# Attention over 4096 memory slots on one core: exponentials in pieces of 2048 columns instead of 1024

## The chip, the cores and the metric

The kernel runs on one core of a Trainium2 chip, in one launch. The metric is the time of that launch in microseconds on the device; the median of the runs is compared. All arrays are fp32 in HBM; the core has TensorE (PE), VectorE (DVE), ScalarE (ACT), GpSimd (POOL) and SyncE (SP), which issues the DMAs.

## The reference

32 x 256 = 8192 tokens of width 128 pass through an attention over a fixed memory of 4096 slots, and then through a four-layer feed-forward part with 512 hidden columns; each is followed by a residual and a layer norm. Only the attention's output is used.

```python
q = hidden @ Wq.T + bq                                  # 8192 x 128
scores = q @ memory_keys.T / sqrt(128)                  # 8192 x 4096
probs = softmax(scores)
x = layernorm(x + (probs @ memory_values) @ Wo.T + bo)
h = silu(x @ w1.T * s1) * (x @ w2.T * s2)
h = gelu(h @ h1.T * s_h1);  h = gelu(h @ h2.T * s_h2)
x = layernorm(x + h @ w3.T * s3)
```

## The kernel before

Every fp32 product is made of a high part (rounded to fp32r) and a low part (what the rounding left). So each product takes two or three matmuls.

The attention (`attention`, from line 76) works on PAIRS = 32 pairs of token tiles of 128 tokens. It runs in frames, `frame(f, ...)`: each engine has its own frame function, all written out by hand, and the frames are passed through by `frames` (line 164). A frame has STEPS = 16 steps t. The rows below speak of these pieces of work:

- TensorE (L390 to L429): in step t of frame f it scores 512 columns of one tile of pair f (L408 to L410, three matmuls; the first eight steps are tile 0, the others tile 1), and then multiplies two chunks of probabilities of an earlier pair by the values (L424 and L426, twice), which is step s of that pair, s = t, pair f - 2. It waits for GpSimd's `split` there (L417). At t = 8 it also projects the next pair's q (L385, L398).
- VectorE (L351 to L377): for each j = 0 to 7 it moves 1024 scores from PSUM to `rows` with their maximum (L362); after four of them it finds the row maximum and the bias of the exponential (L366, L368). Behind each move it transposes, in 32 x 32 blocks, a piece whose exponentials are done (L331, `turn_piece`). A move of pair f must wait until the same piece of pair f - 1 has been sent (L361).
- SyncE (L200 to L231): `exchange` sends each turned piece of 1024 columns from `rows` to `slot_p` in four DMAs (L211), 32 a frame. Before the first piece of pair p it waits until GpSimd has finished pair p - 2 (L209, `split`). At j = 3 it stores a result (L228) and at j = 6 it loads tokens (L179).
- ScalarE (L292 to L311): in each step it copies 512 columns of `slot_p` to `pT` as the high part (`high_part`, L290), called H0 to H15 here by the step t in which it stands. H14 and H15 are s = 0 and 1 of a pair, H0 is s = 2, H1 is s = 3 and so on to H13, s = 15. H14 waits until all eight pieces of its pair have landed (L288). At t = 8 it writes the high part of q (L265). After the copy of each even step it takes the exponential of 1024 columns in place in `rows` (`exp_piece`, L281), with the sum of each row into `den`; called E0, E2, ... to E14 here. E0 to E6 are tile 1 of pair f - 1, E8 to E14 tile 0 of pair f. They wait for the bias of their tile. At t = 1 a part of a finished result is copied (L311).
- GpSimd (L245 to L252): in each step it subtracts the high part from the probabilities (L251), the low part of `pT`. TensorE's step s needs it.

`pT` is a ring of 8 steps. The feed-forward part (`ffn`, L434) runs after the attention over blocks of 512 tokens; at its start VectorE adds up the parts of each row's sum (L672).

Of the kernel before, what the change touches and what calls it, by code (L numbers as in the profile page):

```python
# [19 lines left out]
FP32 = mybir.dt.float32  # L20
# [4 lines left out]
AX = mybir.AxisListType  # L25

P = 128
TOKENS = 32 * 256
SLOTS = 4096
# [7 lines left out]
STEPS = 2 * SLOTS // SC  # L37
PIECE = 1024
PIECES = SLOTS // PIECE
T_LAG = 14  # L40
PV_LAG = 16
RING = 8
# [33 lines left out]
def attention(nc, xT, wqT, bq, kT, v, weights, o_dram, o_stored, den, keys, rows, low_max):  # L76
# [3 lines left out]
    with ctx:  # L80
# [38 lines left out]
        scored, bias_ready, exped = map(sem, ("scored", "bias_ready", "exped"))  # L119
# [14 lines left out]
        def row_piece(tile, k):  # L134
            return rows[:, tile * SLOTS + k * PIECE:tile * SLOTS + (k + 1) * PIECE]
# [123 lines left out]
        @block_ctx.scalar  # L259
        def _(act):  # L260
            def q_high_part(p, par):

                act.wait_ge(q_projected, p + 1)
                at_least(act, scored, 8 * p - 8)
                nc.scalar.activation(q_buf[:, par, 0, :], q_ps[:, 0:2 * P], ACT.Identity,  # L265
                                     bias=bq_col[:, :]).then_inc(q_high, 1)


            act.wait_ge(spare_ready, 1)
            nc.scalar.activation(table_spare[:, :], table_spare[:, :], ACT.Exp).then_inc(spare_ready, 1)  # L270
            act.wait_ge(bq_loaded, 16)
            q_high_part(0, 0)
            for n in range(PIECES):
                act.wait_ge(k_loaded[n], 16)
                nc.scalar.activation(piece(k_hi, n), piece(k_raw, n), ACT.Copy).then_inc(k_high, 1)

            def exp_piece(p, tile, k):

                act.wait_ge(bias_ready, 2 * p + tile + 1)
                s = row_piece(tile, k)  # L280
                nc.scalar.activation(s, s, ACT.Exp, bias=bias[:, tile:tile + 1], scale=SCALE,  # L281
                                     accum_out=den[:, bass.ds((2 * p + tile) * PIECES + k, 1)]).then_inc(exped, 1)

            def high_part(p, pp, s):

                if s == 0:
                    for n in range(2 * PIECES):
                        act.wait_ge(sent[n // PIECES][n % PIECES], 16 * GROUPS * (p + 1))  # L288
                at_least(act, pv_done, 16 * p + s - RING + 1)
                nc.scalar.activation(halves(s % RING, 0), slots_first(pp, s), ACT.Copy).then_inc(highed, 1)  # L290

            def frame(f, par):  # L292
                for t in range(STEPS):
                    p, s = part_step(f, t, T_LAG)
                    if valid(p, PAIRS):
                        high_part(p, 1 - par if t >= T_LAG else par, s)
                    if t == 8 and valid(f + 1, PAIRS):
                        q_high_part(f + 1, 1 - par)
                    if t % 2 == 0:
                        tile, k = (1, t // 2) if t < 8 else (0, (t - 8) // 2)  # L300
                        if valid(f - tile, PAIRS):
                            exp_piece(f - tile, tile, k)
                    if is_step(f, 0) and t in (4, 5, 6, 7):
                        n = t - 4
                        for g in range(GROUPS):
                            act.wait_ge(v_loaded[g], 16)
                        nc.scalar.activation(piece(v_hi_flat, n), piece(v_raw, n), ACT.Copy).then_inc(v_high, 1)
                    if t == 1 and valid(f - 3, PAIRS):
                        act.wait_ge(pv_done, 16 * f - 32)
                        at_least(act, o_ready, f - 3)  # L310
                        nc.scalar.activation(o_tmp[:, :], o_ps[:, 1 - par, 2 * P:], ACT.Copy).then_inc(o_half, 1)  # L311

            frames(act, frame)

        @block_ctx.vector
        def _(dve):
            def q_low_part(p, par):

                dve.wait_ge(q_high, p + 1)
                nc.vector.scalar_tensor_tensor(out=q_buf[:, par, 1, :], in0=q_ps[:, 0:2 * P],  # L320
                                               scalar=bq_col[:, :], in1=q_buf[:, par, 0, :].bitcast(FP32),
                                               op0=ALU.add, op1=ALU.subtract).then_inc(q_split, 1)

            q_low_part(0, 0)
            for n in range(0, PIECES, 2):
                k_low_part(dve, nc.vector, n)

            def turn_piece(p, tile, k):

                dve.wait_ge(exped, 8 * p + 4 * tile + k + 1)  # L330
                nc.vector.transpose(row_piece(tile, k), row_piece(tile, k)).then_inc(turned, 1)  # L331

            def find_low_weights():

                dve.wait_ge(w_loaded, 16 * len(weights))
                dve.wait_ge(scored, 8 * PAIRS)
                nc.vector.tensor_copy(keys[:, 0:W_COLS], w_raw[:, :]).then_inc(w_high, 1)
                dve.wait_ge(w_high, 1)
                room = 2 * SLOTS - W_COLS
                for n, at in enumerate(range(0, W_COLS, room)):  # L340
                    cols = min(room, W_COLS - at)
                    left = keys[:, W_COLS:W_COLS + cols]
                    at_least(dve, w_maxed, n)
                    nc.vector.tensor_tensor(left, w_raw[:, at:at + cols], keys[:, at:at + cols].bitcast(FP32),
                                            ALU.subtract).then_inc(w_low, 1)
                    dve.wait_ge(w_low, n + 1)
                    nc.vector.reduce_max(low_parts[:, n:n + 1], left.bitcast(FP32), AX.X, apply_absolute_value=True).then_inc(w_maxed, 1)
                dve.wait_ge(w_maxed, 3)
                nc.vector.reduce_max(low_parts[:, 3:4], low_parts[:, 0:3], AX.X).then_inc(w_maxed, 1)

            def frame(f, par):  # L351
                for j in range(2 * PIECES):
                    tile, k = divmod(j, PIECES)
                    before = turned_piece(f, j)
                    if j == PIECES and valid(f + 1, PAIRS):
                        q_low_part(f + 1, 1 - par)
                    if valid(f, PAIRS):

                        dve.wait_ge(scored, 8 * f + j + 1)
                        if not is_step(f, 0):  # L360
                            dve.wait_ge(sent[tile][k], 16 * GROUPS * f)  # L361
                        nc.vector.tensor_scalar(row_piece(tile, k), s_ps[:, j % 2, :], 1.0, None,  # L362
                                                ALU.mult, ALU.max, accum_out=part_max[:, tile, k:k + 1]).then_inc(scores_moved, 1)
                    if valid(f, PAIRS) and k == PIECES - 1:
                        dve.wait_ge(scores_moved, 8 * f + j + 1)
                        nc.vector.reduce_max(row_max[:, tile:tile + 1], part_max[:, tile, :], AX.X).then_inc(row_maxed, 1)  # L366
                        dve.wait_ge(row_maxed, 2 * f + tile + 1)
                        nc.vector.tensor_scalar(bias[:, tile:tile + 1], row_max[:, tile:tile + 1], -SCALE, None,  # L368
                                                ALU.mult).then_inc(bias_ready, 1)
                    if valid(before[0], PAIRS):  # L370
                        turn_piece(*before)
                    if is_step(f, PAIRS) and j == 5:
                        find_low_weights()
                    if j == 1 and valid(f - 3, PAIRS):
                        dve.wait_ge(o_half, f - 2)
                        at_least(dve, o_stored, 16 * (f - 3))
                        nc.vector.tensor_tensor(o_sum[:, :], o_ps[:, 1 - par, 0:2 * P], o_tmp[:, :], ALU.add).then_inc(o_ready, 1)  # L377

            frames(dve, frame)
# [54 lines left out]
def ffn(nc, x_rows, woT, bo, scale_cols, o_dram, o_stored, den, keys, rows, low_max, out_rows):  # L434

    ctx = ExitStack()
    with ctx:
# [15 lines left out]
        den_sum = sb("den_sum", [P, TOKENS // P], FP32)  # L453
# [215 lines left out]

        @block_ctx.vector  # L670
        def _(dve):
            nc.vector.reduce_sum(den_sum[:, :], den[:, :].rearrange("p (t k) -> p t k", k=PIECES), AX.X).then_inc(rden_ready, 1)  # L672
            dve.wait_ge(rden_ready, 1)
            nc.vector.reciprocal(rden[:, :], den_sum[:, :]).then_inc(rden_ready, 1)
            dve.wait_ge(wo_high, 1)
# [212 lines left out]
def program(nc, t, out):  # L888

    o_dram = nc.dram_tensor("o_scratch", (P, TOKENS), FP32).ap()  # L890
    with (
        nc.sbuf_tensor("den", [P, PIECES * TOKENS // P], FP32) as den,
        nc.sbuf_tensor("keys", [P, 2 * SLOTS], FP32R) as keys,
        nc.sbuf_tensor("rows", [P, 2 * SLOTS], FP32) as rows,
        nc.sbuf_tensor("low_max", [P, 1], FP32) as low_max,
# [34 lines left out]
```

## Time and profile before

| | |
|---|---|
| median of 3 runs | 1205.12 us (1204.24 to 1205.73) |
| the profiled execution | 1209.24 us |
| its span, first to last instruction | 1207.4 us |
| mean granted clock of TensorE | 0.972 |
| busy: PE / PE weight loads | 1126.3 us (93%) / 919.2 us (76%) |
| busy: DVE / ACT / POOL | 976.5 us (81%) / 899.4 us (74%) / 734.1 us (61%) |
| DMA queue, share of 16 engines | 57.3% |

The attention takes the first 805 us or so, the feed-forward part the rest. Busy time of TensorE is modelled and its matmuls overlap, so its share doesn't show a stall of some tenths of a microsecond; the start of one matmul to the start of the next does. Register, branch and semaphore instructions are not busy time. In the views in order of time each line gives the start, the duration, the engine, the line of the kernel, and in square brackets the idle time before it with what ended it; merged lines carry a count.

### The profile page before, as it was taken

The page shows a single profiled execution, that of the slowest core. Times are in us where ns is not written, and L with a number is a line of the kernel's source. Part 1 is how long each engine was busy: PE and PEld are TensorE (multiplying, and loading weights), DVE is VectorE, ACT ScalarE, POOL GpSimd, SP SyncE. Part 2 cuts the span into 40 slices and gives each one's busy share as a digit, 9 for nine tenths or more (in the row PEclk, how much of TensorE's full clock was granted, in tenths as well). Part 3 has the DMA queues.
Part 4 walks back from the last instruction along what each step waited for, and adds up shares of the span by engine and source line. Part 5 has one row for each costly group of instructions (what it writes and reads, how often), then busy time and mean ns, then how long its engine had stood idle before and what let it go on. Part 6 is the DMA issues. An engine that isn't in the chain of part 4 may idle for free. (4 is left out here: it accounts for less than half of the span.)

```text
span 1207.4 us, 20221 instructions
## 1 busy us (share of the span) xinstructions
PE 1126.3 (93%) x5376; PEld 919.2 (76%) x5376; DVE 976.5 (81%) x1774; ACT 899.4 (74%) x1579; POOL 734.1 (61%) x608
## 2 busy tenths in 40 slices
PE   4699999999999999999999999745999999999996
PEld 2488788888888888888888887424788888888885
DVE  3888888889888888888888888265678888888875
ACT  4577788878778778778787877613888888888883
POOL 3288889889889889888888888862012112112110
PEclk8899999999999999999999999976999999999998
DMA  7778888888888888888888888811000101101000
GB/s 150 176 164 196 193 189 194 199 189 193 199 188 193 198 189 196 198 191 191 198 193 189 198 187 188 221 31 55 18 27 27 52 26 30 48 26 36 25 10 27
DMA packets 85506, 162.96 MB, mean 135 GB/s; under 512 B 19296, under 2 KB 48864, under 8 KB 85472
## 3 DMA queue, kind: packets, MB, share of 16 engines
q1 hardware_dynamic: 85472, 162.55, 57.3%
q8 instruction: 16, 0.26, 0.1%
q14 instruction: 18, 0.15, 0.0%
HBM read 19.87 MB, written 8.39 MB: 23 GB/s over the span
## 5 line engine op out<-in xcount | busy, mean ns | idle before, releaser
L251 POOL TENSOR_TENSOR pT<-slot_p,pT 128x512 fp32r<-128x512 f32 x512 | 653.8, 1316 | 116.3 <-ACT pT L290 116.3
L424 PE MATMUL o_ps<-pT,v_hi 128*128 128x512 f32 x1024 | 393.0, 406 | 23.1 <-POOL pT L251 22.7
L362 DVE TENSOR_SCALAR_CACHE_REDUCE rows<-s_ps 128x1024 f32<-128x1024 f32 x256 | 313.2, 1224 | 83.4 <-PE s_ps L410 70.3
L290 ACT ACTIVATE pT<-slot_p 128x512 fp32r<-128x512 f32 x512 | 297.7, 619 | 100.6 <-DMA slot_p<-rows 65.0
L331 DVE STREAM_TRANSPOSE rows<-rows 128x1024 f32<-128x1024 f32 x256 | 317.2, 1240 | 2.7 <-ACT rows L281 2.7
L281 ACT ACTIVATE rows<-rows,bias 128x1024 f32<-128x1024 f32 x256 | 292.2, 1142 | 16.2 <-DVE bias L368 14.4
L426 PE MATMUL o_ps<-pT,v_lo 128*128 128x256 f32 x1024 | 288.9, 282 | 0.0
L424 PEld LDWEIGHTS o_ps<-pT,v_hi 128*128 128x128 f32 x1024 | 195.0, 190 | 91.2 <-POOL pT L251 46.1
L408 PE MATMUL s_ps<-keys,q_buf 128*128 128x512 f32 x512 | 210.9, 412 | 21.6 <-DVE rows L362 16.2
L426 PEld LDWEIGHTS o_ps<-pT,v_lo 128*128 128x128 f32 x1024 | 195.8, 191 | 18.9
L802 PE MATMUL ring<-h_hi,keys 128*128 128x512 f32 x512 | 203.6, 398 | 1.7 <-DVE h_lo L705 1.5
L409 PE MATMUL s_ps<-keys,q_buf 128*128 128x512 f32 x512 | 203.1, 397 | 0.0
L587 POOL TENSOR_TENSOR var_eps<-moments,eps 128x4 f32<-128x4 f32 x32 | 11.5, 359 | 315.0 <-DVE moments L720 313.3
L410 PE MATMUL s_ps<-keys,q_buf 128*128 128x512 f32 x512 | 202.8, 396 | 0.0
L803 PE MATMUL ring<-h_lo,keys 128*128 128x512 f32 x512 | 200.5, 392 | 0.0
L408 PEld LDWEIGHTS s_ps<-keys,q_buf 128*128 128x128 f32 x512 | 97.2, 190 | 48.5 <-DVE rows L362 19.1
L641 ACT ACTIVATE gelu<-ring,scales 128x512 f32<-128x512 f32 x128 | 87.9, 687 | 55.7 <-PE ring L803 55.7
L410 PEld LDWEIGHTS s_ps<-keys,q_buf 128*128 128x128 f32 x512 | 97.2, 190 | 23.5
L802 PEld LDWEIGHTS ring<-h_hi,keys 128*128 128x128 f32 x512 | 96.2, 188 | 23.2 <-DVE h_lo L705 2.6
L803 PEld LDWEIGHTS ring<-h_lo,keys 128*128 128x128 f32 x512 | 96.3, 188 | 19.8
L710 DVE TENSOR_TENSOR h_lo<-gelu,h_hi 128x512 fp32r<-128x512 f32 x128 | 81.9, 684 | 25.7 <-ACT h_hi L645 25.4
L409 PEld LDWEIGHTS s_ps<-keys,q_buf 128*128 128x128 f32 x512 | 97.7, 191 | 1.9
(76 smaller groups left out, 1102.1 us busy)
## 6 DMA issues: line engine op xcount, KB each, us to landing
slot_p<-rows SPq DMA_DIRECT2D x1024, 128.0 KB, 2.3
x_in<-in_xT SPq DMA_DIRECT2D x32, 128.0 KB, 2.1
o_scratch<-o_sum SPq DMA_DIRECT2D x32, 128.0 KB, 1.9
o_in<-o_scratch SPq DMA_DIRECT2D x16, 256.0 KB, 2.9
x_in<-in_x SPq DMA_DIRECT2D x16, 256.0 KB, 3.2
out<-y_out SPq DMA_DIRECT2D x16, 256.0 KB, 2.3
slot_p<-in_kT SPq DMA_DIRECT2D x4, 512.0 KB, 6.4
slot_p<-in_v SPq DMA_DIRECT2D x4, 512.0 KB, 12.2
```

The costliest lines, as they stand in the source:

```text
L251: nc.gpsimd.tensor_tensor(halves(s % RING, 1), slots_first(pp, s), halves(s % RING, 0).bitcast(FP32), ALU.subtract).then_inc(split, 1)
L281: nc.scalar.activation(s, s, ACT.Exp, bias=bias[:, tile:tile + 1], scale=SCALE, accum_out=den[:, bass.ds((2 * p + tile) * PIECES + k, 1)]) ...
L290: nc.scalar.activation(halves(s % RING, 0), slots_first(pp, s), ACT.Copy).then_inc(highed, 1)
L331: nc.vector.transpose(row_piece(tile, k), row_piece(tile, k)).then_inc(turned, 1)
L362: nc.vector.tensor_scalar(row_piece(tile, k), s_ps[:, j % 2, :], 1.0, None, ALU.mult, ALU.max, accum_out=part_max[:, tile, k:k + 1]).then_ ...
L408: nc.tensor.matmul(out, q_h, k_h, start=True, stop=False)
L409: nc.tensor.matmul(out, q_h, k_l, start=False, stop=False)
L410: last = nc.tensor.matmul(out, q_l, k_h, start=False, stop=True)
L424: nc.tensor.matmul(o_ps[:, pp, :], v_hi[:, 2 * s + c, :], pT[:, s % RING, c, :], start=first, stop=False, skip_group_check=True)
L426: last = nc.tensor.matmul(o_ps[:, pp, 0:2 * P], v_lo[:, 2 * s + c, :], pT[:, s % RING, c, 0:2 * P], start=False, stop=final, skip_group_ch ...
L802: nc.tensor.matmul(out, wh, hh, start=n == 0, stop=False)
L803: last = nc.tensor.matmul(out, wh, hl, start=False, stop=final and not low_weights)
```

## The change

The exponential instruction covers EXP = 2048 columns instead of PIECE = 1024. A tile of 4096 score columns then takes two instead of four, in steps t = 0, 4, 8 and 12 of a frame, E0, E4, E8 and E12. Each writes one partial row sum, so `den` has two columns for each tile instead of four and L672 adds up two. VectorE's transposes, of 1024 columns as before, wait for the half that holds their piece. Moves, transposes, DMAs, copies and matmuls are the same as before, in the same order.

```diff
+EXP = 2 * PIECE
+EXPS = SLOTS // EXP
...
-            def exp_piece(p, tile, k):
+            def exp_half(p, tile, k):
 
                 act.wait_ge(bias_ready, 2 * p + tile + 1)
-                s = row_piece(tile, k)
+                s = rows[:, tile * SLOTS + k * EXP:tile * SLOTS + (k + 1) * EXP]
                 nc.scalar.activation(s, s, ACT.Exp, bias=bias[:, tile:tile + 1], scale=SCALE,
-                                     accum_out=den[:, bass.ds((2 * p + tile) * PIECES + k, 1)]).then_inc(exped, 1)
+                                     accum_out=den[:, bass.ds((2 * p + tile) * EXPS + k, 1)]).then_inc(exped, 1)
...
-                    if t % 2 == 0:
-                        tile, k = (1, t // 2) if t < 8 else (0, (t - 8) // 2)
+                    if t % 4 == 0:
+                        tile, k = (1, t // 4) if t < 8 else (0, (t - 8) // 4)
                         if valid(f - tile, PAIRS):
-                            exp_piece(f - tile, tile, k)
+                            exp_half(f - tile, tile, k)
...
-                dve.wait_ge(exped, 8 * p + 4 * tile + k + 1)
+                dve.wait_ge(exped, 4 * p + 2 * tile + k // 2 + 1)
...
-            nc.vector.reduce_sum(den_sum[:, :], den[:, :].rearrange("p (t k) -> p t k", k=PIECES), AX.X).then_inc(rden_ready, 1)
+            nc.vector.reduce_sum(den_sum[:, :], den[:, :].rearrange("p (t k) -> p t k", k=EXPS), AX.X).then_inc(rden_ready, 1)
...
-        nc.sbuf_tensor("den", [P, PIECES * TOKENS // P], FP32) as den,
+        nc.sbuf_tensor("den", [P, EXPS * TOKENS // P], FP32) as den,
```

## Rows read from the trace of the kernel before

**Rows 1.** Busy time by stretch: PE, PEld, DVE, ACT, POOL, then granted clock, DMA.
```profile
300.00:400.00 100.00, 99.98 (x498) 82.91 (x497) 88.99 (x132) 79.86 (x149) 87.53 (x71) 1.00 0.85 195
```

**Rows 2.** In order of time, TensorE's matmuls: start us, us, engine, line.
```profile
407.70 0.51 PE L424 MATMUL o_ps<-pT,v_hi 128*128 128x512 f32 x1
...
409.35 0.50 PE L424 MATMUL o_ps<-pT,v_hi 128*128 128x512 f32 x1
...
417.81 0.39 PE L424 MATMUL o_ps<-pT,v_hi 128*128 128x512 f32 x1
...
419.65 0.39 PE L424 MATMUL o_ps<-pT,v_hi 128*128 128x512 f32 x1
...
423.82 0.39 PE L424 MATMUL o_ps<-pT,v_hi 128*128 128x512 f32 x1
...
430.78 0.40 PE L424 MATMUL o_ps<-pT,v_hi 128*128 128x512 f32 x1
```

**Rows 3.** In order of time, GpSimd: frame starts at 198.79, 406.34, 429.06, 705.42 us.
```profile
198.79 1.30 POOL L251 TENSOR_TENSOR pT<-slot_p,pT 128x512 fp32r<-128x512 f32 x1 [1.16 <-ACT pT L290]
...
406.34 1.30 POOL L251 TENSOR_TENSOR pT<-slot_p,pT 128x512 fp32r<-128x512 f32 x1 [1.60 <-ACT pT L290]
408.00 12.58 POOL L251 TENSOR_TENSOR pT<-slot_p,pT 128x512 fp32r<-128x512 f32 x10 [0.35 <-ACT pT L290]
421.60 6.31 POOL L251 TENSOR_TENSOR pT<-slot_p,pT 128x512 fp32r<-128x512 f32 x5 [1.02 <-ACT pT L290]
...
705.42 1.30 POOL L251 TENSOR_TENSOR pT<-slot_p,pT 128x512 fp32r<-128x512 f32 x1 [1.17 <-ACT pT L290]
```

**Rows 4.** Waits, 200 to 700 us: who for whom, total us, times, longest.
```profile
POOL pT L251 <- ACT pT L290: 62.4, 66, 1.7
...
PEld o_ps L424 <- POOL pT L251: 11.0, 29, 0.6
```

**Rows 5.** In order of time, ScalarE.
```profile
405.63 0.63 ACT L290 ACTIVATE pT<-slot_p 128x512 fp32r<-128x512 f32 x1 [2.92 <-PE o_ps L426]
406.17 1.14 ACT L281 ACTIVATE rows<-rows,bias 128x1024 f32<-128x1024 f32 x1
...
419.75 1.15 ACT L281 ACTIVATE rows<-rows,bias 128x1024 f32<-128x1024 f32 x1
...
420.90 1.14 ACT L290 ACTIVATE pT<-slot_p 128x512 fp32r<-128x512 f32 x2
...
428.35 0.63 ACT L290 ACTIVATE pT<-slot_p 128x512 fp32r<-128x512 f32 x1 [2.48 <-DMA slot_p<-rows]
...
431.35 1.15 ACT L281 ACTIVATE rows<-rows,bias 128x1024 f32<-128x1024 f32 x1 [0.18 <-DVE bias L368]
```

**Rows 6.** Waits of SyncE's own queue, 200 to 700 us.
```profile
SPq L211 <- POOL pT L251: 21.9, 21, 1.3
```

**Rows 7.** In order of time, SyncE's DMA issues.
```profile
404.77 0.51 SPq L211 DMA_DIRECT2D slot_p<-rows  x1
...
414.82 0.60 SPq L211 DMA_DIRECT2D slot_p<-rows  x1
...
427.93 0.51 SPq L211 DMA_DIRECT2D slot_p<-rows  x1
```

**Rows 8.** ScalarE's groups, 200 to 700 us: busy us, mean ns, idle before.
```profile
L290 ACT ACTIVATE pT<-slot_p 128x512 fp32r<-128x512 f32 x350 | 203.8, 619 | 57.4 <-PE o_ps L426 32.6 <-DMA slot_p<-rows 24.8
L281 ACT ACTIVATE rows<-rows,bias 128x1024 f32<-128x1024 f32 x174 | 198.7, 1142 | 4.1 <-DVE bias L368 2.6
```

**Rows 9.** ScalarE's groups by form, 0 to 60 us: a copy of 1024 columns.
```profile
L307 ACT ACTIVATE v_hi<-slot_p 128x1024 fp32r<-128x1024 f32 x4 | 3.9, 1044 | 11.2 <-DMA slot_p<-in_v 11.2
```

**Rows 10.** In order of time, VectorE: the move j = 3.
```profile
418.01 1.23 DVE L362 TENSOR_SCALAR_CACHE_REDUCE rows<-s_ps 128x1024 f32<-128x1024 f32 x1 [0.40 <-PE s_ps L410]
```

**Rows 11.** The page's DMA issues: KB each, us to landing.
```profile
slot_p<-rows SPq DMA_DIRECT2D x1024, 128.0 KB, 2.3
```

## Prediction

> **What bounds the kernel now.** I read the clock and busy time by stretch first, then the waits, then each engine's instructions in order of time through two frames. The attention stage runs as frames, one for each pair of token tiles, each of 16 steps of TensorE. From about 100 us to 750 us TensorE is busy all the time by its rows, at the full granted clock (2.4 GHz), and ScalarE 80% of it [rows 1]. So ScalarE's total is no bound; its order is what counts.
>
> A busy TensorE can still hide lost time, so I take the frame apart. One step is 1.39 us (s = 8 to s = 11 is 4.17 us for three steps), the step with the q projection is 1.84 us (417.81 to 419.65), 0.45 us more, and 16 x 1.39 + 0.45 = 22.7 us would be a frame without any wait. GpSimd's first subtraction of a pair comes at 198.79 us and again at 705.42 us, 22 frames later: 506.63 / 22 = 23.03 us a frame [rows 2, 3]. About 0.3 us of each frame is lost. The waits say where: weight loads of line 424 wait for GpSimd's L251 29 times in 22 frames, and GpSimd waits for ScalarE's L290 three times a frame, 62.4 us in all [rows 4]. In time order these three are 1.60 us before s = 0, 0.35 us before s = 1 and 1.02 us before s = 11 [rows 3].
>
> Two things stand behind s = 0. ScalarE waits for the DMA of the last turned piece (2.48 us, [rows 5]), and SyncE, which issues 34 DMAs a frame, may start a pair only when GpSimd has finished s = 15 of the pair two before: it waits for that 21 times, 21.9 us in all [rows 6], and its first issue at 427.93 us follows GpSimd's end at 421.60 + 6.31 = 427.91 us [rows 3, 7]. This closes a loop over two frames: s = 8 on TensorE, the exponential E8 of that step (0.10 us after it), the copy H9 behind it (1.15 us after E8 starts), GpSimd's s = 11 (0.70 us after H9 starts) to 15 (6.31 us), SyncE's issues up to the last landing (404.77 to 428.35 us, 23.58 us), H14 to TensorE's s = 0 (405.63 to 407.70, 2.07 us), and eight steps with the projection, 8 x 1.39 + 0.45 = 11.6 us, plus 0.26 us lost at s = 1 (1.65 instead of 1.39 us) [rows 2, 3, 5, 7]. The sum is 45.8 us, two frames take 2 x 23.03 = 46.06. The loop is what loses TensorE its 0.3 us a frame, and one exponential, E8, lies on it.
>
> **The price of the wide exponential.** Two pieces of 1024 columns take 1142 ns each, and the next instruction starts 1.15 us after the first [rows 5, 8]. No row has 2048 columns. A copy takes 1044 ns for 1024 columns and 619 ns for 512 [rows 8, 9], so 512 columns more cost 425 ns and 1024 more cost 0.85 us: the wide one would hold ScalarE 1.15 + 0.85 = 2.00 us. The outer bounds: 1.15 us (the second half for nothing, which the copies speak against) and twice 1.15 = 2.30 us (joining saves nothing). I take 2.00, since a copy in the same sizes on the same engine is the nearest row. Saved for ScalarE: 4 x (2.30 - 2.00) = 1.2 us a frame, and ScalarE has 20 us of idle time in every 100, so this is worth nothing by itself. What it costs is that what stands directly behind each of the four that remain (E0, E4, E8, E12) starts 0.85 us later, while E2, E6, E10 and E14 are gone.
>
> The Trainium skill has a formula for this (ScalarE: Activation LUTs, What ACT_TABLE_LOAD costs): with a bias per partition about 280 ns + 0.833 ns a column, which would be about 1990 ns at 2048 columns. By its figures the join saves some 0.28 us; by the rows 0.30.
>
> **Where it falls, place by place.**
> - E0 and H1 (start of the frame). E0 waits for the bias (0.18 us, at 431.35), 0.57 us after TensorE's s = 0 at 430.78 [rows 2, 5]; nothing ahead of it can be moved. H1 then starts at 431.35 + 2.00 = 433.35, GpSimd's s = 3 at 434.05 (+0.70), ends 435.35 (+1.30), TensorE starts s = 3 at 435.40 (+0.05, as 408.00 + 1.30 leads to 409.35). Without a wait it would be at 430.78 + 3 x 1.39 = 434.95. A new stall of 0.45 us, and the first product after a wait lasts 0.51 instead of 0.40 us [rows 2], so 0.55 us. Queued behind E0 are also the copy of the result (L311) and H2; both have slack.
> - H14, E14, H15. The piece exponential between H14 and H15 (406.17) is gone. GpSimd's 0.35 us gap at s = 1 goes, and with it TensorE's 0.26 us there. It doesn't add to a gain at s = 3: whatever delay s = 0 and s = 1 have now only stands in for a part of the 0.55 us.
> - E4 and H5: counted from s = 0, H1 starts at 2.57 us, L311 and three copies (0.52 us from one to the next, 1.14 less 0.62 us, [rows 5]) bring E4 to about 4.9 and H5 to 6.9 us, so GpSimd could start s = 7 at 7.6 us. It comes to it at 3.27 + 4 x 1.26 = 8.3 us and isn't held. That cover of 0.7 us is gone if the wide one holds ScalarE over 2.7 us.
> - E8 and H9: H9 at 419.75 + 2.00 = 421.75, GpSimd 422.45 to 423.75, TensorE 423.80, where s = 11 stands at 423.82 now [rows 2]. No local stall, but no slack is left either: E8 can't start earlier, since its bias hangs on the move j = 3. GpSimd ends s = 15 0.85 us later, and SyncE starts 0.85 us later.
> - E12 and H13: H13 starts 4 x 0.52 + 2.00 = 4.1 us after H9, so GpSimd could start s = 15 at 4.8 us; it comes to it at 0.70 + 4 x 1.26 = 5.7 us. No cost, 0.9 us of cover.
> - VectorE's transposes: a half is ready 2 us after E0, E4, E8 or E12 starts. Between the bias that E0 (E8) waits for and the first transpose of its half, VectorE has two moves of 1.23 us each and at least one transpose of as many columns [rows 10], so over 2.5 us; E4's and E12's halves are turned two frames' eighths later still. No wait; an exponential that starts late by over 1 us would make one. DMA order and sizes don't change. The sums' reduction at L672 reads half as much once, at nothing.
>
> **The sum.** TensorE's own frame becomes 22.74 + 0.55 = 23.3 us. The loop becomes 46.06 + 0.85 - 0.26 = 46.65 us for two frames, 23.3 us each. Both give the same, and they don't add: a late s = 0 is time in which s = 3 gets ready. A third loop is near: SyncE's start to the last issue of piece (0,3) 10.05 us (404.77 to 414.82), landing 2.3 us, VectorE's move of the next frame to E8 1.74 us (418.01 to 419.75), then 2.00 + 0.70 + 6.31: 23.1 us [rows 3, 5, 7, 10, 11]. So 23.3 against 23.03 us, 0.3 us in each of the 30 frames (2 to 31) that both score and multiply: 9 us. At the end the last pair's transfers start once 0.85 us later. Together +9.8 us. Against the profiled execution, 1209.24 us (its span 1207.4 and 1.8 around it), that is 1219 us; that execution is 4.1 us above the median of the runs shown, so the median should be 1205.1 + 9.8 = 1214.9 us.
>
> **Rivals.**
> 1. Slower by more (0.20). The three loops lie within 0.2 us, so they may hold each other up, or the wide instruction costs the full 2.30 us (then the change doesn't do for ScalarE what it says). At 2.30 us s = 3 stalls 0.85 and s = 11 0.4 us: 22.74 + 1.25 = 24.0 us a frame, 0.96 x 30 = 29 us, 1234 us. For it: the coincidence of the loops. Against: the copies' slope.
> 2. No difference (0.14). SyncE has small gaps inside its issues (waits for transposes, the x load) that a later start closes. If it wins back the 0.85 us, and s = 3 is hidden behind the s = 0 delay that stays, a frame is 23.05 us and the time about 1206 us. Against: the local stall at s = 3 hangs on the bias, not on SyncE.
> 3. Faster (0.10). The gap at s = 1 and the 1.2 us of ScalarE decide: three copies stand together ahead of E0, GpSimd stays ahead of TensorE and all waits go. The frame falls to 22.74 us, 0.29 x 30 = 9 us, 1196 us. It decides only if H1 is in time, that is if the wide exponential holds ScalarE less than 2.00 - 0.45 = 1.55 us, or E0 starts 0.45 us earlier. The rows speak against both.
>
> The Trainium skill has rules on both sides (Perfetto Trace Analysis, Optimizing Scalar/DVE Operations): larger operations can help where the engine is saturated, and where it isn't but causes bubbles elsewhere, breaking instructions up may finish work sooner. With ScalarE at 80% the second applies; the first would be rival 3.
>
> **The numbers.** My forecast has 0.56 (1208 to 1222 us by itself), rival 1 0.20, rival 2 0.14, rival 3 0.10. A measurement of this kernel can tell about 0.2%, 2.4 us, from no change. Slower by more than that: 0.56 + 0.20 = 0.76; within 0.14; faster 0.10. The range leaves out rival 3 and the last of rival 1: 1205.5 to 1231 us.
>
> **What would show it.** Right: L281 rows of about 1.98 us; GpSimd's gaps a frame at s = 3 and s = 11 (about 1.9 us) and none at s = 1; TensorE waiting at s = 3 in every frame; 23.3 us between GpSimd's first subtractions. Wrong: L281 near 2.2 us or below 1.6 us; no wait at s = 3; a wait of VectorE's L362 for DMA or of L331 for ScalarE in every frame (then the third loop, or a transpose that I called covered, sets the frame).

## The result and the profile after

The changed kernel takes 1222.8 us (median of 4 runs, 1220.7 to 1223.9) against 1205.3 us (median of 4 runs of the kernel before): ratio 1.0145, 95% interval 1.0127 to 1.0162. It is slower by 17.5 us. The forecast was 1214.9 us, slower by 9.8 us.

Both profiled executions, a second one of each kernel, and all experiments below can be compared by one number that hardly varies: the mean length of a frame, from the first to the last copy of q's high part on ScalarE between about 190 and 715 us (21 or 22 frames). It is 23.04 us in the first profile of the kernel before and 23.02 us in a second one, though their spans are 1207.4 and 1203.5 us; it is 23.54 and 23.53 us in two profiles of the changed kernel. So 0.51 us in each of 30 frames makes 15 us; the rest of the 17.5 us lies outside the steady frames, and where is not shown.

The page of the changed kernel (part 1, and of part 5 the groups that answer to the lines of before):

```profile
PE 1135.1 (93%) x5376; PEld 916.0 (75%) x5376; DVE 976.4 (80%) x1774; ACT 865.5 (71%) x1323; POOL 733.0 (60%) x608
...
L292 ACT ACTIVATE pT<-slot_p 128x512 fp32r<-128x512 f32 x512 | 285.8, 619 | 89.2 <-DMA slot_p<-rows 86.3
...
L283 ACT ACTIVATE rows<-rows,bias 128x2048 f32<-128x2048 f32 x128 | 256.5, 2004 | 48.6 <-DVE bias L370 48.0
```

ScalarE has 34 us less work (865.5 against 899.4 us) and the kernel is slower. A wide exponential takes 2004 ns. The waits, 200 to 700 us, for [rows 4]; the lines of the kernel are two further down than before:

```profile
POOL pT L253 <- ACT pT L292: 72.3, 65, 2.0
ACT q_buf L267 <- PE q_ps L387: 55.4, 21, 2.7
ACT pT L292 <- DMA slot_p<-rows: 50.0, 21, 2.5
DVE rows L364 <- DMA slot_p<-rows: 31.6, 75, 0.6
DVE rows L364 <- PE s_ps L412: 31.0, 74, 0.9
ACT rows L283 <- DVE bias L370: 24.7, 33, 1.0
PEld o_ps L426 <- POOL pT L253: 23.5, 53, 0.6
```

TensorE's weight loads wait for GpSimd 53 times and 23.5 us instead of 29 times and 11.0 us. The new entry is VectorE's: its moves wait 75 times, 31.6 us in all, for DMAs that empty `rows`; before it was 4 times, 2.1 us:

```profile
DVE rows L362 <- DMA slot_p<-rows: 2.1, 4, 0.6
```

SyncE's own wait for GpSimd, [rows 6] before:

```profile
SPq L213 <- POOL pT L253: 35.3, 21, 1.7
```

GpSimd in order of time, two frames, for [rows 3]:

```profile
388.15 3.79 POOL L253 TENSOR_TENSOR pT<-slot_p,pT 128x512 fp32r<-128x512 f32 x3 [0.78 <-ACT pT L292]
392.76 10.07 POOL L253 TENSOR_TENSOR pT<-slot_p,pT 128x512 fp32r<-128x512 f32 x8 [0.82 <-ACT pT L292]
404.78 6.31 POOL L253 TENSOR_TENSOR pT<-slot_p,pT 128x512 fp32r<-128x512 f32 x5 [1.96 <-ACT pT L292]
411.82 3.79 POOL L253 TENSOR_TENSOR pT<-slot_p,pT 128x512 fp32r<-128x512 f32 x3 [0.72 <-ACT pT L292]
416.47 10.10 POOL L253 TENSOR_TENSOR pT<-slot_p,pT 128x512 fp32r<-128x512 f32 x8 [0.86 <-ACT pT L292]
```

The pattern is 3, 8 and 5 subtractions: a gap before s = 3 (behind E0) and a larger one, 1.96 us here, before s = 11 (behind E8), none before s = 1. TensorE shows both where they reach it, in order of time:

```profile
406.14 0.51 PE L426 MATMUL o_ps<-pT,v_hi 128*128 128x512 f32 x1 [0.17 <-POOL pT L253]
...
417.82 0.50 PE L426 MATMUL o_ps<-pT,v_hi 128*128 128x512 f32 x1 [0.19 <-POOL pT L253]
```

The first is s = 11, the second s = 3 of the next pair. And SyncE and VectorE over the same frames, the starts of SyncE's loop, and the last issue of piece (0,3), in order of time:

```profile
387.40 0.51 SPq L213 DMA_DIRECT2D slot_p<-rows  x1
...
394.91 0.59 SPq L213 DMA_DIRECT2D slot_p<-rows  x1
...
396.02 0.51 SPq L213 DMA_DIRECT2D slot_p<-rows  x1
...
397.84 0.59 SPq L213 DMA_DIRECT2D slot_p<-rows  x1
...
411.12 0.51 SPq L213 DMA_DIRECT2D slot_p<-rows  x1
...
421.17 0.59 SPq L213 DMA_DIRECT2D slot_p<-rows  x1
...
434.50 0.51 SPq L213 DMA_DIRECT2D slot_p<-rows  x1
```

VectorE's move j = 2 and the moves j = 3 of both frames:

```profile
397.40 1.23 DVE L364 TENSOR_SCALAR_CACHE_REDUCE rows<-s_ps 128x1024 f32<-128x1024 f32 x1 [0.47 <-DMA slot_p<-rows]
...
400.35 1.23 DVE L364 TENSOR_SCALAR_CACHE_REDUCE rows<-s_ps 128x1024 f32<-128x1024 f32 x1 [0.56 <-DMA slot_p<-rows]
...
423.71 1.22 DVE L364 TENSOR_SCALAR_CACHE_REDUCE rows<-s_ps 128x1024 f32<-128x1024 f32 x1 [0.19 <-PE s_ps L412]
```

ScalarE in order of time: E8 and H9 to H12 of one frame, H14, H15 and H0, E0, and of the next frame the high part of q and E8:

```profile
402.08 2.01 ACT L283 ACTIVATE rows<-rows,bias 128x2048 f32<-128x2048 f32 x1 [0.38 <-DVE bias L370]
...
404.09 2.18 ACT L292 ACTIVATE pT<-slot_p 128x512 fp32r<-128x512 f32 x4
...
411.11 1.68 ACT L292 ACTIVATE pT<-slot_p 128x512 fp32r<-128x512 f32 x3 [2.33 <-DMA slot_p<-rows]
413.78 2.01 ACT L283 ACTIVATE rows<-rows,bias 128x2048 f32<-128x2048 f32 x1 [0.99 <-DVE bias L370]
...
424.94 0.48 ACT L267 ACTIVATE q_buf<-q_ps,bq_col 128x256 fp32r<-128x256 f32 x1 [2.64 <-PE q_ps L387]
425.46 2.01 ACT L283 ACTIVATE rows<-rows,bias 128x2048 f32<-128x2048 f32 x1
```

This is the forecast's third loop. Around it once: SyncE starts pair p's pieces (387.40), issues the last DMA of piece (0,3) (397.84), VectorE can then overwrite that piece (400.35), the bias follows, E8 (402.08), H9 (404.09), GpSimd's s = 11 to 15 (404.78 to 411.09), and SyncE starts the next pair (411.12): 23.72 us. The next round, 411.12 to 434.50 us, takes 23.38 us; there the move j = 3 waits 0.19 us for TensorE, and E8 follows directly behind the high part of q, which had waited for TensorE too. So in this half of the pattern the loop and TensorE's own order arrive within about 0.1 us of each other (the last DMA of piece (0,3) landed 2.39 us after its issue, at 423.56 us; the bias was ready at 425.32 us, the high part of q at 425.42 us), while in the other half the loop comes last by itself. The mean, 23.55 us, is the frame.

### The profile page after: what moved, and what is told of

Same layout as the page of the kernel before. It is cut to its first block and busy times, and to the rows that moved or that the text cites. A ratio compares the mean times of both kernels' runs of the same rounds, so it can differ in the third digit from the quotient of the medians.

```text
span 1220.2 us, 19913 instructions
## 1 busy us (share of the span) xinstructions
PE 1135.1 (93%) x5376; PEld 916.0 (75%) x5376; DVE 976.4 (80%) x1774; ACT 865.5 (71%) x1323; POOL 733.0 (60%) x608
## 5 line engine op out<-in xcount | busy, mean ns | idle before, releaser
L364 DVE TENSOR_SCALAR_CACHE_REDUCE rows<-s_ps 128x1024 f32<-128x1024 f32 x256 | 312.8, 1222 | 97.0 <-PE s_ps L412 49.2
L292 ACT ACTIVATE pT<-slot_p 128x512 fp32r<-128x512 f32 x512 | 285.8, 619 | 89.2 <-DMA slot_p<-rows 86.3
L283 ACT ACTIVATE rows<-rows,bias 128x2048 f32<-128x2048 f32 x128 | 256.5, 2004 | 48.6 <-DVE bias L370 48.0
L412 PEld LDWEIGHTS s_ps<-keys,q_buf 128*128 128x128 f32 x512 | 97.6, 191 | 23.1
```

What stands on the lines that cost most here:

```text
L412: last = nc.tensor.matmul(out, q_l, k_h, start=False, stop=True)
```

## The experiments

Each ratio is against the kernel before on the same chip; the 95% intervals stand in the text below. "Frame" is the number described above.

| kernel | exponentials | ratio | frame, us |
|---|---|---|---|
| before | 8 narrow | 1 | 23.04, 23.02 |
| changed | E0, E4, E8, E12 wide | 1.0145, again 1.0139 | 23.54, 23.53 |
| e1_pairs | narrow, two at a time in those places | 1.0237 | 23.93 |
| e2_tile1_wide | E0, E4 wide | 1.0052 | 23.24 |
| e5_e0_wide | E0 wide | 1.0050 | 23.24 |
| e3_tile0_wide | E8, E12 wide | 1.0136 | 23.49 |
| e6_e8_wide | E8 wide | 1.0137 | 23.49 |
| e10_e8_later | all wide, E8 behind H9 | 1.0032 | 23.24 |
| e8_x_by_act | changed, token load by ScalarE | 1.0078 | 23.33 |
| e4_wide_later | all wide, all one step later | 0.9962 | 22.86 |
| e9_wide_q_after | e4, q's high part behind H9 too | 0.9918 | 22.72 |
| e7_narrow_later | all narrow, all one step later | 0.9910 | 22.72 |

**Is it the width or the place?** The kernel before with lists of sizes and steps; the unused columns of `den` are set to zero at the start. In e1 all sizes are one piece:

```diff
+EXP_SIZES = ((1, 1, 1, 1), (1, 1, 1, 1))
+EXP_STEPS = ((8, 8, 12, 12), (0, 0, 4, 4))
...
-                    if t % 2 == 0:
-                        tile, k = (1, t // 2) if t < 8 else (0, (t - 8) // 2)
-                        if valid(f - tile, PAIRS):
-                            exp_piece(f - tile, tile, k)
+                    for tile in range(2):
+                        for n, step in enumerate(EXP_STEPS[tile]):
+                            if t == step and valid(f - tile, PAIRS):
+                                exp_part(f - tile, tile, n)
```

> Pieces of 1024 columns as before, but two directly one behind the other in the places of the wide ones (steps 0, 4, 8, 12). Theory (what costs is that H1 and H9 stand behind 2048 columns of exponentials, whatever the instruction): two pieces hold ScalarE about 2.27 us instead of 2.01, H1 and H9 come 0.26 us later than in the changed kernel, the frame is 0.2 to 0.3 us longer than its 23.54 us: 1227 to 1232 us. Rival A (the wide instruction itself disturbs others, by its width or its long hold on the memory): about the time of before, 1205 to 1210 us.

1235.5 us, ratio 1.0237 (1.0217 to 1.0256). The rival falls: with no wide instruction at all, only with its order, the kernel is slower still. The wide one is the better of the two in the same place, by nearly 1%. The theory holds in kind but was too low: the frame grew by 0.39 us against the changed kernel, not by the 0.26 us of the longer hold. The hold itself is 2.29 us, from the first exponential to H9 (409.41 to 411.70):

```profile
409.41 1.16 ACT L285 ACTIVATE rows<-rows,bias 128x1024 f32<-128x1024 f32 x1
...
411.70 2.18 ACT L294 ACTIVATE pT<-slot_p 128x512 fp32r<-128x512 f32 x4
```

GpSimd's gaps here:

```profile
412.39 6.32 POOL L254 TENSOR_TENSOR pT<-slot_p,pT 128x512 fp32r<-128x512 f32 x5 [1.94 <-ACT pT L294]
419.19 3.80 POOL L254 TENSOR_TENSOR pT<-slot_p,pT 128x512 fp32r<-128x512 f32 x3 [0.47 <-ACT pT L294]
424.35 10.07 POOL L254 TENSOR_TENSOR pT<-slot_p,pT 128x512 fp32r<-128x512 f32 x8 [1.36 <-ACT pT L294]
```

The gap before s = 3 is 1.36 us instead of 0.86 us. Here the two stalls add in every frame: between 200 and 700 us TensorE starts s = 3 on average 2.08 us after s = 2, and s = 11 1.68 us after s = 10, instead of 1.39 us, and the step behind each is 0.11 us longer. That is 1.2 us over the 22.72 us of a frame without waits, the whole of the 23.93 us.

**Which of the four costs?** The same kernel with EXP_SIZES = ((1, 1, 1, 1), (2, 2)) and steps (8, 10, 12, 14), (0, 4) for e2; the other way round for e3.

> Only tile 1 (E0, E4) has wide exponentials; tile 0 keeps four pieces. Theory (E0 holds up s = 3 by about 0.55 us a frame, E8 not at all): a frame of 23.2 to 23.3 us, 1210 to 1215 us, TensorE waits at s = 3 and not at s = 11. Rival B (only what lies on the loop through SyncE costs, that is E8): no loss here, or a small gain from the gap at s = 1, 1201 to 1206 us.

1.0052 (1.0035 to 1.0069), frame 23.24 us: the stall at s = 3, as forecast (TensorE starts s = 3 on average 1.75 us after s = 2, and s = 11 1.39 us after s = 10), and rival B falls. GpSimd's rows show the gap before s = 3, and at s = 11 less than before:

```profile
408.31 2.55 POOL L254 TENSOR_TENSOR pT<-slot_p,pT 128x512 fp32r<-128x512 f32 x2 [0.36 <-ACT pT L294]
411.54 10.05 POOL L254 TENSOR_TENSOR pT<-slot_p,pT 128x512 fp32r<-128x512 f32 x8 [0.67 <-ACT pT L294]
422.35 6.32 POOL L254 TENSOR_TENSOR pT<-slot_p,pT 128x512 fp32r<-128x512 f32 x5 [0.76 <-ACT pT L294]
```

> Only tile 0 (E8, E12) has wide exponentials; tile 1 keeps four pieces. Theory (E8 lengthens both loops by 0.85 us; the one through SyncE and the rows' buffer is 23.4 to 23.7 us long in the changed kernel): 23.4 to 23.55 us a frame, 1217 to 1223 us, nearly all of the change's loss, since the loop, not the stall at s = 3, sets its frame. If instead the two stalls simply add, this one and the tile-1 kernel share the 17.5 us: 1211 to 1214 us here.

1.0136 (1.0115 to 1.0158), frame 23.49 us. Tile 0 alone gives nearly the whole loss, and the parts sum to more than the whole: 0.22 us a frame (e2) and 0.47 us (e3) against 0.51 us together. They hide in each other.

One step further, with a single wide exponential in each kernel, sizes ((1, 1, 1, 1), (2, 1, 1)) for e5 and ((2, 1, 1), (1, 1, 1, 1)) for e6:

> Only E0 is wide (pieces 0 and 1 of tile 1). Theory (E4 has 0.7 us of cover ahead of H5 and costs nothing): as with both of tile 1 wide, 1.0035 to 1.007. If E4 took part there, this one is below 1.003.

> Only E8 is wide (pieces 0 and 1 of tile 0); pieces 2 and 3 and all of tile 1 stay 1024 wide. Theory (E8 alone carries the tile-0 loss, since E12 has 0.9 us of cover ahead of H13): the same as with both wide, 1.012 to 1.015 of the time before. If E12 takes part (H13, s = 15, SyncE's start), it is below 1.010.

1.0050 (1.0032 to 1.0068) and 1.0137 (1.0122 to 1.0151), with the same frames as e2 and e3 to 0.01 us. E4 and E12 cost nothing; their cover (0.7 and 0.9 us in the forecast) held. e6 also keeps the narrow exponential between H14 and H15, which e3 doesn't, with the same frame: that one costs nothing beside E8 either.

**E8 put right alone.** The changed kernel with

```diff
-                    if t % 4 == 0:
+                    if t in (0, 4, 9, 12):
```

> The changed kernel with E8 alone one step later (behind H9); E0, E4 and E12 stay wide and in place. Theory (E8 carries what the change loses beyond the stall at s = 3): the loops get shorter by 2 us or more, no wait at s = 11, and what stays is the stall at s = 3 of 0.55 us: 23.3 us a frame at most, 1.000 to 1.006 of the time before. Rival (the width or E0 alone carries the loss): 1.010 and above.

1.0032 (1.0019 to 1.0044), frame 23.24 us in every frame. So of the changed kernel's 0.51 us a frame, 0.3 us goes with E8's place, and what stays is the stall that e2 and e5 show. Besides the gap before s = 0 (x3 follows), GpSimd's gaps are now before s = 3 (x9 follows) and before s = 12 (x4 follows), behind E8. TensorE starts s = 12 on time, 1.39 us after s = 11:

```profile
406.01 3.80 POOL L253 TENSOR_TENSOR pT<-slot_p,pT 128x512 fp32r<-128x512 f32 x3 [1.20 <-ACT pT L292]
410.96 11.28 POOL L253 TENSOR_TENSOR pT<-slot_p,pT 128x512 fp32r<-128x512 f32 x9 [1.15 <-ACT pT L292]
423.00 5.06 POOL L253 TENSOR_TENSOR pT<-slot_p,pT 128x512 fp32r<-128x512 f32 x4 [0.75 <-ACT pT L292]
```

**Does the loop through SyncE set the frame?** The changed kernel, the token load moved from SyncE's j = 6 to ScalarE, behind E8. ScalarE's instructions are the same otherwise; SyncE's wait for the projection of q goes with the load:

```diff
-                    if j == 6 and valid(f + 2, PAIRS):
-                        sp.wait_ge(q_projected, f + 2)
-                        load_x(f + 2)
...
+                    if t == 8 and valid(f + 2, PAIRS):
+                        act.dma_start(x_in[:, :], xT[:, bass.ds((f + 2) * 2 * P, 2 * P)]).then_inc(x_loaded, 16)
```

> The changed kernel, with the token load (one DMA a frame, 0.7 to 0.9 us of SyncE's time between the pieces (0,1) and (0,3)) issued by ScalarE behind E8 instead of by SyncE. Theory (in the changed kernel the loop SyncE, rows free, move j = 3, bias, E8, H9, s = 15 sets the frame): it becomes 0.7 us shorter, VectorE's waits for the DMA go, and the next limit is the stall at s = 3: 23.2 to 23.3 us a frame, 1.005 to 1.010 of the time before. Rival (only ScalarE's hold counts, the rows' buffer doesn't): no change against the changed kernel, 1.013 to 1.016.

1.0078 (1.0062 to 1.0093), frame 23.33 us. ScalarE's hold is the same (E8 at 399.25, H9 at 401.26 us), and 0.2 us a frame came back; the rival falls, the loop was the limit. Not the whole 0.7 us came back, since TensorE's stall at s = 3 is then the next limit (s = 3 starts on average 1.77 us after s = 2). VectorE's waits for DMA halved, they didn't go:

```profile
DVE rows L363 <- PE s_ps L411: 40.5, 108, 0.5
DVE rows L363 <- DMA slot_p<-rows: 16.9, 43, 0.6
```

**The exponentials one step later.** In e4 the changed kernel's `t % 4 == 0` becomes `t % 4 == 1`, so H1 and H9 run ahead of E0 and E8.

> The wide exponentials stand one step later (steps 1, 5, 9, 13), so H1 and H9 run ahead of E0 and E8. Theory: both holds are gone, GpSimd has four pieces in hand when E0 starts, no gap at s = 11; frame 22.75 to 22.9 us, 1197 to 1203 us, faster than before. Rival A (the width itself): stays at 1215 to 1223 us. Rival B (SyncE's loop): also faster, since GpSimd's end of s = 15 comes earlier, but no better than before if SyncE's 34 issues are the limit: 1203 to 1206 us.

1202.5 us, 0.9962 (0.9941 to 0.9983): the same four wide instructions, 1.8% faster than in their places of the change (0.9962 against 1.0145). In e9 q's high part also moves behind H9 (`t == 8` becomes `t == 9` at `q_high_part`), and in e7 the kernel before has its narrow pieces at odd steps (`t % 2 == 0` becomes `t % 2 == 1`):

> The wide exponentials one step later, and the high part of q also behind H9 (step 9), so H9 no longer waits for the q projection. Theory: GpSimd has no wait left before s = 11 or s = 12, TensorE's frame is at its own 22.74 us in all frames: 0.993 to 0.996 of before. If SyncE's 34 issues (21.9 us with their gaps) and the landing now set the frame, nothing is gained over the version before it: 0.996 to 0.997.

> The kernel before with its pieces of 1024 columns one step later (steps 1, 3, ... 15), so that each stands behind one copy more. Theory (the place decides, the width is worth little by itself): H9 leaves 1.15 us earlier as it did in the wide one placed later, the frame is 22.8 to 22.9 us, 0.994 to 0.998 of before, like the wide one placed later. Rival (the width gives that gain): 0.999 to 1.002.

0.9918 (0.9905 to 0.9932) and 0.9910 (0.9892 to 0.9929): both better than forecast, both with a frame of 22.72 us, the 22.7 us that TensorE needs by itself. In e7 GpSimd still waits, before s = 0 (2.08 us) and before s = 12 (0.35 us), but TensorE has steps in hand there, and its weight loads have no wait for GpSimd left between 200 and 700 us:

```profile
399.81 15.23 POOL L251 TENSOR_TENSOR pT<-slot_p,pT 128x512 fp32r<-128x512 f32 x12 [2.08 <-ACT pT L290]
415.39 5.06 POOL L251 TENSOR_TENSOR pT<-slot_p,pT 128x512 fp32r<-128x512 f32 x4 [0.35 <-ACT pT L290]
```

SyncE's wait for GpSimd fell from 21.9 us to

```profile
SPq L211 <- POOL pT L251: 9.3, 22, 0.4
```

e7, at 1195.3 us, beats both kernels with one character changed in the kernel before. The rival of e7, that the width gave e4's gain, falls: narrow pieces gain more in that place.

**Both kernels again.**

> The kernel before, unchanged, with a second profile, since the first profiled execution was 4 us above its median. If frames of the unprofiled runs are shorter than 23.03 us, this one should show it: a span of 1203 to 1205 us and a frame of 22.9 us. If the 4 us lie elsewhere, the frame is 23.03 us again.

> The changed kernel, unchanged, beside the kernel before on the same chip. All theories: 1.0127 to 1.0162 of it again; the frame 23.5 us, VectorE's moves waiting for SyncE's DMAs in every frame.

The frame of before was 23.02 us again: the 4 us of its first profile lie almost wholly outside the steady frames (of the 3.9 us between the two spans, 1.9 us up to the attention's last product, of these 0.3 us in the 22 frames, and 2.0 us behind it). The changed kernel gave 1.0139 (1.0115 to 1.0163), frame 23.53 us, and VectorE waited for DMAs 75 times again.

## Why the prediction was right in direction, and what it mis-sized

The measured 1222.8 us lies inside the stated range, but just above the 1208 to 1222 us that the forecast gave its own theory. And a sign that it had named for being wrong came true: VectorE's moves wait for DMAs, 75 times between 200 and 700 us, and the third loop, not the two of its sum, sets the frame.

- Price of the wide exponential: 2.00 us of hold from the slope of the copies. Measured 2004 ns of duration, and 2.01 us from E8 to H9 (402.08 to 404.09). Two narrow ones, put at 2.30 us, hold it for 2.29 us in e1. Right. The Trainium skill's formula (ScalarE: Activation LUTs, What ACT_TABLE_LOAD costs), about 1990 ns, agrees with 2004.
- E0 and H1: a new stall at s = 3, TensorE's frame 23.3 us. The kernels in which it stands alone have 23.24 us (e2, e5, e10). Right within 0.06 us. Over 30 frames against 23.02 that is 7 us, and they measured 4.4 to 6.5 us over before.
- H15: the gap at s = 1 went and gave nothing, as said (e3 and e6).
- E4, E12, transposes: no cost, shown for E4 and E12 by e5 and e6; all 256 transposes together waited 1.6 us for ScalarE, against 2.7 us before.
- E8 and H9, the sum's loops: here the size failed, by a term of the sum read from one frame alone. The third loop was put at 23.1 us, below the 23.3 us of the other two, and so left out of the sum; it is 23.55 us. Term by term: from the last issue of piece (0,3) to VectorE's overwriting it the forecast had 2.3 us, the median landing, and it is 2.51 us where the DMA is the last to come (397.84 to 400.35; the landing itself 2.39 us) and 2.54 us in the other frame, where the move waits for TensorE at the end (421.17 to 423.71); the way from SyncE's start to that issue was 10.05 us in the frame that was read and is 10.44 us in the other (387.40 to 397.84), since SyncE's gap between two pieces is 1.11 us there (394.91 to 396.02), where it is 0.7 us elsewhere. 0.2 us and, on average, another 0.2 us: 23.1 becomes 23.5. With it 0.5 x 30 = 15 us would have been forecast instead of 9. The longer way could have been read before the change: in the trace of the kernel before, one frame ahead of the one that was read, it is 10.44 us too.

```profile
381.90 0.51 SPq L211 DMA_DIRECT2D slot_p<-rows  x1
...
392.34 0.59 SPq L211 DMA_DIRECT2D slot_p<-rows  x1
```

- The claim at E8 that there is "no local stall": it assumed that the bias stays where it is on TensorE's clock. The late move j = 3 shifts the bias, E8 starts 0.38 us after it could (402.08), and s = 11 stalls too (406.14, 1.73 us after s = 10). In every second frame it comes 1.7 us after s = 10, in the others 1.40 us.
- Rival 1 named both, the coincidence of the loops with 0.20, and its price for the full 2.30 us. The outcome lies between the forecast's 23.3 us and that rival's 24.0 us: the loops hold each other up, and the instruction doesn't cost 2.30 us. e1 is that price made real, frame 23.93 us and 28 us slower, where rival 1 had 24.0 us and 29 us; its two stalls are 0.80 and 0.40 us, where rival 1 had 0.85 and 0.4. Rival 2 fell: SyncE won nothing back, its way to the last issue of piece (0,3) takes 10.05 and 10.44 us before and after. Rival 3 fell, though what it asked for, H1 in time, is what e4 and e7 give, by place and not by width.

The rule of the Trainium skill on breaking up instructions where an engine isn't saturated but causes bubbles (Perfetto Trace Analysis, Optimizing Scalar/DVE Operations) is borne out where the places are equal: wide at 0.9962, narrow at 0.9910, each one step later. With q's high part behind H9 the wide ones reach the same frame of 22.72 us (e9), so with that place too put right the width cost nothing. And e1 shows that breaking up without moving doesn't do it: left in the same places, the pieces cost 0.9% more than the wide ones.

## What to carry to other kernels

An instruction on an engine that works in order holds what stands behind it by its length, so joining two is paid for by the first consumer behind the joined one, and whether that engine is 80% or 70% busy says nothing about it. Ask for each joined instruction which copy stands directly behind it and how many pieces its consumer has in hand; putting that copy ahead was worth 1.8% here for the wide exponentials and 0.9% for the narrow ones, the choice of size in the same place 0.5 to 0.9%, for the wide ones in the early place and for the narrow ones in the later. Where several loops through different engines have lengths within 0.3 us of the frame, sum each of them in both halves of an alternating pattern, and take the time from the last issue to the consumer's start, not the median landing.

## What was not expected of the hardware

SyncE's stream has a gap of 1.11 us between two pieces in every second frame, 0.4 us more than elsewhere. The program loop `frames` runs frames 4 to 29 two at a time, and piece (0,3) is the first that SyncE sends in a frame. In the changed kernel's trace the wide gap stands ahead of frames 6, 8, ... 28 (1.10 to 1.17 us), which is where the loop goes round; inside its body it is 0.70 us, and between frames written out behind one another 0.63 or 0.64 us. So its place is shown; that the branch back itself takes the time, and not something else done there, was not tested. And the steady frame repeats to 0.02 us from one execution to another while whole executions of the kernel before spread from 1204 to 1211 us: effects of 0.1 us a frame (3 us in all) can be read from a single profile that the time of a single execution can't show.
